# Convolution taps that read the x projection in its PSUM bank

**Profiler page.** One profiled execution on the slowest core, in us unless ns is written; L12 is line 12 of the kernel. 1 busy time (PEld: TensorE's weight loads), 2 busy tenths in 40 slices (PEclk: granted clock), 3 DMA queues, 4 the chain that ended last, 5 costly groups with the idle time before them and its releaser, 6 DMA issues.

```text
span 535.5 us, 11435 instructions; the slowest of 8 cores (521.0 to 535.5 us)
## 1 busy us (share of the span) xinstructions
PE 431.3 (81%) x4082; PEld 339.4 (63%) x4082; DVE 354.1 (66%) x657; ACT 287.7 (54%) x484; POOL 194.9 (36%) x171
## 2 busy tenths in 40 slices
PE   0928874737796888696968698993998999999997
PEld 0302474714675676475756476782887888888886
DVE  3899800274889999999999989433366666664110
ACT  1423798455686667768786858522026565653000
POOL 0899994003451643746565653631000000000000
PEclk9977966956979898969789888996999999999999
DMA  6989930061061616544523553045000323510000
GB/s 171 331 252 297 294 132 2 2 197 59 2 204 60 178 71 122 223 90 168 154 104 81 173 158 79 11 105 176 1 1 1 120 80 120 173 65 1 31 22 31
DMA packets 20920, 60.78 MB, mean 114 GB/s; under 512 B 3744, under 2 KB 9728, under 8 KB 18176
## 3 DMA queue, kind: packets, MB, share of 16 engines
q1 hardware_dynamic: 20864, 60.04, 37.3%
HBM read 50.48 MB, written 9.56 MB: 112 GB/s over the span
## 4 chain that ended last, share of the span: by engine, by line
PE 35%; DVE 18%; issue 15%; DMA 6%; ACT 3%; POOL 1%; SPq 1%; DVEq 0%; ACTq 0%; POOLq 0%
PE m_nb L729 10%; PE m_pg L729 9%; PE m_pi L729 8%; DVE m_acc L623 5%; DVE m_dec L1205 4%; DMA m_rs<-scratch_rs 4%; DVE m_dec L1211 3%; PE m_py L729 2%; PE m_pt L729 2%; DMA w_st<-in_W_in 1%; DVE m_yg L1223 1%; POOL m_yg L1522 1%; DMA scratch_rs<-m_sd 1%; PE m_pt L780 1%; DVE m_xt L1197 1%
## 5 line engine op out<-in xcount | busy, mean ns | idle before, releaser
L729 PE MATMUL m_pi<-m_xsp,w_hi 128*128 128x257 f16 x576 | 113.1, 301 | 1.4 <-ACT m_acc L992 1.4
L729 PE MATMUL m_pi<-m_xsp,w_lo 128*128 128x257 f16 x288 | 86.2, 299 | 0.0
L623 DVE SCALAR_TENSOR_TENSOR m_acc<-m_xb,m_cw,m_acc 128x257 f32<-128x257 f32 x102 | 80.8, 850 | 0.0
L729 PEld LDWEIGHTS m_pi<-m_xsp,w_hi 128*128 128x128 f16 x576 | 58.8, 107 | 18.8 <-issue 5.8
L231 PE MATMUL s_rot<-s_wd_in,s_had 128*128 128x512 f32 x64 | 35.4, 692 | 25.6 <-DMA s_wd_in<-in_W_down 13.4
L446 POOL TENSOR_TENSOR w_lo<-w_st,w_hi 128x1024 f16<-128x1024 f32 x18 | 46.5, 2587 | 20.3 <-ACT w_st L441 20.2
L729 PE MATMUL m_nb<-m_xsp,w_hi 128*128 128x257 f16 x256 | 44.1, 273 | 1.2 <-ACT m_xs L1170 1.1
L729 PE MATMUL m_pg<-m_xsp,w_hi 128*128 128x257 f16 x256 | 44.1, 273 | 0.0
L231 PEld LDWEIGHTS s_rot<-s_wd_in,s_had 128*128 128x128 f32 x64 | 11.8, 216 | 48.4 <-issue 48.4
L1205 DVE TENSOR_TENSOR_SCAN m_dec<-m_dec,m_nb 128x257 f32<-128x257 f32 x64 | 38.6, 663 | 0.0
L267 ACT ACTIVATE s_wd_out<-s_rot 128x512 f32<-128x512 f32 x32 | 22.3, 698 | 29.7 <-PE s_rot L231 29.0
(11 more groups left out here) (315 smaller groups left out, 1201.9 us busy)
## 6 DMA issues: line engine op xcount, KB each, us to landing
m_dec<-scratch_decay SPq DMA_DIRECT2D x16, 772.0 KB, 5.7
w_st<-in_W_in SPq DMA_DIRECT2D x9, 1024.0 KB, 10.8
w_st<-in_W_ug SPq DMA_DIRECT2D x16, 512.0 KB, 6.7
s_wd_in<-in_W_down SPq DMA_DIRECT2D x4, 1024.0 KB, 13.0
scratch_turned<-s_wd_out SPq DMA_DIRECT2D x16, 256.0 KB, 5.4
s_wd_in<-scratch_turned SPq DMA_DIRECT2D x4, 1024.0 KB, 11.2
scratch_w_down<-s_wd_out SPq DMA_DIRECT2D x4, 1024.0 KB, 12.0
m_o_st<-in_W_out SPq DMA_DIRECT2D x8, 512.0 KB, 7.8
```

Source lines behind the costliest of these rows:

```text
L623: nc.vector.scalar_tensor_tensor(out=total[:, j, :], in0=raw[:, j, k:k + L], scalar=cw[:, c + j, k:k + 1], in1=total[:, j, :], op0=ALU.mul ...
L729: ins = nc.tensor.matmul(dst, lhs, rhs, start=start and k == first and m == 0, stop=end and k == stop - 1 and m == 2)
```

**Old kernel.**

- median of 3 runs: 535.07 us (533.41 to 541.72)
- the profiled execution, its own time: 537.29 us
- span of the profiled core (slowest): 535.5 us (cores: 521.0 to 535.5)
- granted TensorE clock, the profiled core: 0.892 of full
- PE busy: 431.3 us (81%)
- DVE (VectorE) busy: 354.1 us (66%)
- ACT (ScalarE) busy: 287.7 us (54%)
- POOL (GpSimd) busy: 194.9 us (36%)

**Reference program.**

```python
zxbcdt = (hidden_states @ W_in + b_in) * mup_vector
z      = zxbcdt[..., :2048]
xBC    = zxbcdt[..., 2048:2048 + 2560]
# causal depthwise convolution: 4 taps over the tokens, zeros ahead of the first
conv   = conv_general_dilated(xBC_t, conv_w[:, None, :], (1,), [(3, 0)], feature_group_count=2560)
xBC    = silu(conv + conv_b)
x, B, C = xBC[..., :2048], xBC[..., 2048:2304], xBC[..., 2304:]
y      = (scan over tokens of x, B, C, dt) + D * x
y      = y * silu(z)
y      = y * rsqrt(mean of squares in a group) * norm_w
out    = y @ W_out + b_out
```

**Modification.** The older taps of x are computed straight from the PSUM bank. ScalarE writes `total` alone. The scale `mup` is folded into the tap weights (`cwm`), the bias of the three taps into `bi4`, and since no zeros stand ahead of the first token in the bank, the bias of the taps that reach before it is taken off the first three tokens (`early`). x takes banks 0 and 1 until its last tap; the two z tiles take bank 2 in turn, and on TensorE the first z tile moves ahead of the transposes.

```diff
+        cwm, bi4, early = sb("cwm", [P, ZT, 3]), sb("bi4", [P, ZT]), sb("early", [P, ZT, 3])
 ...
@@ TensorE
             def project_x(u):
                 g, b = at(u)
                 pe.wait_ge(keep["w_lo_done"], 2 * (g + 2))
                 for j in range(2):
-                    project(Unit.x(u) + j, 1 + g, j, b)
-
-            def project_z(u):
+                    if u:
+                        pe.wait_ge(convolved, 6 * Unit.pair(u - 1) + 5 + j)
+                    else:
+                        pe.wait_ge(tile_free, 7 + j)
+                    project(pi[j], 1 + g, j, b, tile_full)
+
+            def project_z(u, j):
                 g, b = at(u)
-                for j in range(2):
-                    project(Unit.z(u) + j, 1 + g, 2 + j, b)
+                pe.wait_ge(tile_free, Unit.z(u) + 1 if j else Unit.z(u - 1) + 2 if u else 6)
+                project(pi[2], 1 + g, 2 + j, b, tile_full)
 ...
             for u in range(UNITS):
                 if u + 1 < UNITS:
                     project_x(u + 1)
 ...
+                if u + 1 < UNITS:
+                    project_z(u + 1, 0)
                 transpose_x(u)
                 c_times_b(u)
                 if u + 1 < UNITS:
-                    project_z(u + 1)
+                    project_z(u + 1, 1)
@@ ScalarE
             def evacuate_x(u):
                 if u:
                     act.wait_ge(activated, Unit.pair(u) - 1)
-                evacuate(Unit.x(u), 2 * (u // NB), *of_unit(u))
+                else:
+                    act.wait_ge(setup, 17)
+                for j in range(2):
+                    c = 2 * (u // NB) + j
+                    act.wait_ge(tile_full, Unit.x(u) + j + 1)
+                    A(of_unit(u)[:, j, :], pi[j][:, 0:L], ACT.Identity, scale=sc3[:, c:c + 1], bias=bi4[:, c:c + 1]).then_inc(tile_free, 1)
 ...
             for u in range(UNITS):
                 if u + 1 < UNITS:
                     evacuate_x(u + 1)
+                    gate_tile(u + 1, 0)
                 split_o(u)
+                if u + 1 < UNITS:
+                    gate_tile(u + 1, 1)
 ...
-                if u and u + 1 < UNITS:
-                    gates(u + 1)
@@ VectorE
             def convolve_x(u):
-                convolve(dve, convolved, Unit.pair(u), *of_unit(u), 2 * (u // NB), Unit.x(u))
+
+                p, c, total = Unit.pair(u), 2 * (u // NB), of_unit(u)
+                if u == 0:
+                    dve.wait_ge(setup, 17)
+                dve.wait_ge(tile_free, Unit.x(u) + 2)
+                TT(total[:, :, 0:3], total[:, :, 0:3], early[:, c:c + 2, :], ALU.subtract).then_inc(x_early, 1)
+                for i in range(6):
+                    k, j = i // 2, i % 2
+                    if i == 2:
+                        dve.wait_ge(x_early, u + 1)
+                    if k:
+                        dve.wait_ge(convolved, 6 * p + i - 1)
+                    STT(out=total[:, j, 3 - k:L], in0=pi[j][:, 0:L - 3 + k], scalar=cwm[:, c + j, k:k + 1], in1=total[:, j, 3 - k:L],
+                        op0=ALU.mult, op1=ALU.add).then_inc(convolved, 1)
```

More of the change, by code:

```diff
@@ L530, in of_unit @@
         def of_unit(u):
-            return (xb0[:, 0, :, :], xs[:, 1, :, :]) if u == 0 else (xb[:, u % 2, :, :], acc[:, u % 2, :, :])
+            return xs[:, 1, :, :] if u == 0 else acc[:, u % 2, :, :]
         RING_ST, RING_UG = 4, 6
@@ L586, in layer_block @@
         tile_full, tile_free, convolved, activated = sem("tile_full"), sem("tile_free"), sem("convolved"), sem("activated")
+        x_early = sem("x_early")
         cb_activated, cb_convolved, c_scaled, c_tapped = sem("cb_activated"), sem("cb_convolved"), sem("c_scaled"), sem("c_tapped")
         transposed, cb_done, xt_done, scanned, weighted = sem("transposed"), sem("cb_done"), sem("xt_done"), sem("scanned"), sem("weighted")
-        heads_done, y_step, gated, squared, sq_summed = sem("heads_done"), sem("y_step"), sem("gated"), sem("squared"), sem("sq_summed")
+        heads_done, y_step, gated, squared = sem("heads_done"), sem("y_step"), sem("gated"), sem("squared")
         norm_mm, rs_out, rs_in, sd_done, rs_done, normed, hi_done, lo_done = sem("norm_mm"), sem("rs_out"), sem("rs_in"), sem("sd_done"), sem("rs_done"), sem("normed"), sem("hi_done"), sem("lo_done")
@@ L749, in time_steps, with project, project_cb @@
                 three(pt[rows, 0:L], 0, KT, lambda k: (keep["wdt_hi"][:, k, :], keep["wdt_lo"][:, k, :]), tokens_of(b), dt_mm, 1)
-            def project(tile, n, col, b):
+            def project(dst, n, col, b, done):
+                cols = slice(col * P, col * P + P)
+                three(dst[:, 0:L], 0, KT, lambda k: [keep[w][:, n % RING_IN, k, cols] for w in ("w_hi", "w_lo")], tokens_of(b), done, 1)
+            def project_cb(b, col):
+                tile = 4 * b + col
                 if tile >= PB:
                     pe.wait_ge(tile_free, tile - PB + 1)
-                cols = slice(col * P, col * P + P)
-                three(pi[tile % PB][:, 0:L], 0, KT, lambda k: [keep[w][:, n % RING_IN, k, cols] for w in ("w_hi", "w_lo")], tokens_of(b),
-                      tile_full, 1)
+                project(pi[tile % PB], 0, col, b, tile_full)
             def project_x(u):
@@ L845, in _ @@
                 for col in range(4):
-                    project(4 * b + col, 0, col, b)
+                    project_cb(b, col)
                     if b == 0 and col == 0:
@@ L855, in _ @@
             nc.tensor.matmul(py[0][:, 2 * 64:3 * 64], last_dt[:, :], ident[0:NB * HEADS, 0:NB * HEADS], start=True, stop=True).then_inc(tok_mm, 1)
-            project_z(0)
+            project_z(0, 0)
+            project_z(0, 1)
             for u in range(UNITS):
@@ L862, in _ @@
                     pe.wait_ge(o_lo_done, FILL)
-                    pe.wait_ge(tile_free, Unit.x(u) + 2)
+                    pe.wait_ge(convolved, 6 * Unit.pair(UNITS))
                     pe.wait_ge(lo_done, FILL)
                     out_project(0, 0, FILL)
+                if u + 1 < UNITS:
+                    project_z(u + 1, 0)
                 transpose_x(u)
@@ L999, in silu_x, with gate_tile @@
                     act.wait_ge(cb_activated, 2)
-                A(xs[:, u % 4, :, :], of_unit(u)[1], ACT.Silu).then_inc(activated, 1)
-            def gates(u):
+                A(xs[:, u % 4, :, :], of_unit(u), ACT.Silu).then_inc(activated, 1)
+            def gate_tile(u, j):
                 g, b = at(u)
-                if u >= 4:
+                c = 2 * g + j
+                if u >= 4 and j == 0:
                     act.wait_ge(gated, u - 3)
[L1006 to L1009, removed]
+                act.wait_ge(tile_full, Unit.z(u) + j + 1)
+                A(zs[:, u % 4, j, :], pi[2][:, 0:L], ACT.Silu, scale=vm[:, c:c + 1], bias=vb[:, c:c + 1]).then_inc(tile_free, 1)
             def evacuate_x(u):
@@ L1118, in _ @@
             evacuate_x(0)
+            gate_tile(0, 0)
+            gate_tile(0, 1)
             silu_cb(0, 0)
             silu_cb(0, 1)
-            gates(0)
             silu_x(0)
@@ L1129, in _ @@
                 if u == 0:
-                    gates(1)
                     silu_cb(1, 0)
@@ L1278, in _ @@
             nc.vector.tensor_copy(ident_ps, ident[:, :]).then_inc(ident_copied, 1)
+            dve.wait_ge(setup, 9)
+            w0, w1, w2 = (cw[:, 0:ZT, k] for k in range(3))
+            e0, e1, e2 = (early[:, :, k] for k in range(3))
+            xv = vb[:, ZT:2 * ZT]
+            TT(cwm[:, :, :], cw[:, 0:ZT, 0:3], bcast(vm[:, ZT:2 * ZT], 2, 3), ALU.mult).then_inc(setup, 1)
+            TT(e2, xv, w0, ALU.mult).then_inc(setup, 1)
+            TT(e1, xv, w1, ALU.mult).then_inc(setup, 1)
+            TT(e0, xv, w2, ALU.mult).then_inc(setup, 1)
+            dve.wait_ge(setup, 14)
+            TT(e1, e1, e2, ALU.add).then_inc(setup, 1)
+            dve.wait_ge(setup, 15)
+            TT(e0, e0, e1, ALU.add).then_inc(setup, 1)
+            dve.wait_ge(setup, 16)
+            TT(bi4[:, :], bi3[:, 0:ZT], e0, ALU.add).then_inc(setup, 1)
             def tap_cb(i):
```

**Forecast.** VectorE was taken to bound the units at 12.5 us; a 10.9 us loop through TensorE leaves 1.6 us gain, less 0.6 for clock, about 1.0 us times 15, 15 to 16 us: predicted 519 us, range 505 to 532.

**Outcome.** New time over old: 0.973, so faster.

The changed kernel takes 520.68 us (median of 4 runs, 519.01 to 522.16), the kernel before 534.24 us on the same chip: ratio 0.973, 95% interval 0.969 to 0.976.

What follows compares the result with a forecast made beforehand.

Steps and rivals of the forecast that it cites:

- VectorE bounded the units: In the repeated units before the change, VectorE is busy nine tenths and more until about 345 us, 12.5 us a unit.
- a tap would cost 0.463 us: Convolution taps on VectorE with one operand from PSUM cost what output does, 0.463 us, instead of 0.916 us.
- the small subtraction: The added VectorE operation beside the new taps gives back about 0.2 us a unit of the 2.7 us saved.
- the saving of VectorE alone: Over fifteen repeated units, VectorE's cheaper taps less the subtraction would save 15 x 2.5 = 38 us.
- a ring through TensorE: Next x tiles wait for the taps; z tile, transposes, weighing and new taps follow: 10.9 us a unit at full clock.
- gave back some 22 us: Of 38 us saved by VectorE alone, the loop through TensorE and its clock leave 15 to 16 us.
- off the path: ScalarE loses two copies a unit, which was taken not to affect the time.
- The length of a unit: Before the change 84 taps, fourteen units, lie between 170 and 345 us, 12.5 us a unit; about 1.0 us is gained.
- the clock's charge: A granted clock of 0.83 to 0.94 on 5.7 us of TensorE work in the loop costs some 0.6 us a unit.
- The rival: TensorE at half clock in half the units' time: loop 13.8 us, about 553 us; slower by over 2% had chance 0.09.

**Why the prediction was right.**

The forecast was 519 us in a range of 505 to 532; the kernel takes 520.7 us, against 534.2 before. The main cause of the gain is that the three older convolution taps of x no longer read both operands from SBUF. Such a tap collides with GpSimd's reads of SBUF and took 0.916 us; from PSUM it takes 0.471 us. VectorE, which bounded the units, has 31.4 us less to do, and its idle time grew by 16.9 us, mostly in a new wait for TensorE, which leaves 14.4 us.

- That VectorE bounded the units before: right. It was busy 175.5 of 184.6 us. With TensorE's clock brought to 1.00 by extra matmuls in the old kernel, the time did not fall (537.5 us, ratio 1.004).
- That a tap would cost 0.463 us, taken from the nearest operation with one operand in PSUM: right in number, 0.471 us. The reason was not asked. With GpSimd's reads cut in the old kernel, taps from SBUF took 0.481 us, so the place of the operand is hardly dearer in itself, and the difference is GpSimd's reading; its writing alone, a memset within the taps, left them at 2.47 us for six. The Trainium skill, "SBUF — State Buffer", section "Who interferes with whom", says that a VectorE instruction with two SBUF inputs contends with a GpSimd instruction that reads SBUF, through a read interface that they share; the traces agree: six taps took 2.47 us where GpSimd was idle and up to 7.70 us beside it, and never over 2.44 us once one operand came from PSUM.
- That the small subtraction costs 0.2 us: too low. It has two SBUF operands and so is exposed to GpSimd: 0.16 us in most units, 1.73 us at worst, 0.40 us on average.
- That the saving of VectorE alone would be 38 us: it was 31. The six old taps took 5.0 us a unit, not the 5.5 us of six times 0.916 (in the trace a tap starts before the one ahead of it has ended, so the mean of one, times six, is too much); the new taps with the subtraction take 2.8 us.
- That the bank kept until the last tap makes a ring through TensorE, and gives part of the saving back: right. The forecast gave back some 22 us, the trace 16.9 us. With the old taps in the new order the kernel took 541.3 us, ratio 1.010 to before: the order alone gains nothing.
- That this ring sets every unit, at 10.9 us with TensorE at full clock: right for the even units only (the first unit is 0). With eight matmuls, 0.88 us, taken out of it the kernel took 511.2 us, ratio 0.957 to before instead of 0.973, and an even unit fell from 10.2 to 9.3 us. The ring was put too long because the new taps with the subtraction were taken at 3.0 us and take 2.5 to 2.6. Odd units, from unit 5 on, took 11.2 us with those matmuls and without them. Their ring ends in ScalarE, where Silu of x stands behind a square root and two table loads of 1.28 us each. The prediction has no such term; it calls ScalarE off the path.
- The length of a unit was put at 12.5 us before and 11.5 us after. Counted from VectorE's first operation of the first unit (156.92 and 158.08 us) to that of the last (336.35 and 323.18 us), over 15 units, it was 12.0 and 11.0. The stage was taken to be busy to 345 us; the slices show nines to about 335 us only, the stage ended at 341.5 us, and it held more than fourteen units. The difference of 1.0 us held, the two levels didn't. That it held is partly luck: units 2 to 12 gained 1.6 us each, the clock's charge did not come, and the odd units' wait for ScalarE and the ends of the stage (the first unit took 16.2 us, not 13.1) took the surplus back.
- That TensorE's clock would cost 0.6 us a unit in the ring: wrong. Between 190 and 310 us the granted clock was 1.00, against 0.86 before. TensorE used to wait up to 5.4 us for Silu in one piece; its waits are now 1.6 us at most there. That the shorter waits are the reason is not shown.
- The rival (TensorE at half clock in half of the units' time, 553 us) did not come. The clock rose. A loss did come when the first z tile was put behind the transposes, which by the prediction's ring should have helped: 545.6 us, 25 us above the changed kernel. While the granted clock was 1.00 it did help the even units (9.3 us for 10.2), but ScalarE's queue made an odd one 12.5 us; from 225 to 319 us, at a clock of 0.78 to 0.83, every unit took 13.2 us or more. With the input weights' split moved into ScalarE's wait the kernel took 523.8 us: odd units 11.7 to 11.9 us, even ones 9.3 us at a granted clock of 1.00 and 12.1 us at 0.72. So both the queue and the clock made the loss; how the 25 us divide between them is not known, as the queue may also have brought the clock down.

**What to carry to other kernels.**

Before pricing a VectorE operation by its mean, look at its shortest and longest instance: if they differ threefold with one shape, as the taps did here, look for what ran beside it, here GpSimd reading SBUF. Moving one operand to PSUM was worth more here than any of the reorderings. A buffer that is held until its last reader ties the writer into the reader's ring, so sum the ring over all engines, in their program order, ScalarE's queue and table loads too, before moving anything in it. A new order that shortens the ring on one engine can lengthen it on another.

**What was not expected of the hardware.**

The collision of VectorE and GpSimd is not a mild slowing. One operation of six elements per partition, 0.16 us by itself, took 1.73 us, and six taps of 2.47 us took 7.70 us.

Neither the share of busy time nor the longest wait tells TensorE's granted clock. In the kernel before, busy for 96 of 120 us with waits of up to 5.4 us, it was 0.86; in the changed one, busy for 99 of 120 us with waits of 1.6 us at most, 1.00. But with the first z tile behind the transposes and ScalarE's order fitted to it, TensorE was busy for 78 of 90 us and waited 1.8 us at most, and the clock was 0.85; on another core of that execution the waits were as long (1.6 us) and it stayed at 1.00 for 60 of these us. What decides is not shown. The Trainium skill, "TensorE: Matmul & The Clock Gate", section "What's actually happening", has the clock in two states, 1.2 and 2.4 GHz, set by how busy TensorE has lately been. The traces agree in the two states: in the kernel with the z tile moved the granted clock was 1.00 in some stretches of a few microseconds and 0.50 in others, and the four transposes took 0.60 us in the full state and 0.99 us after a wait of 3.5 us.
